# Ranks of edges by a key histogram and a table look-up in place of comparison passes, in a four-layer GNN kernel

## The edit

- **Histogram.** A key is split into `hi = key >> 7` (79 values) and `lo = key & 127`. DVE builds one-hot rows of both for all 2,500 edges (125 x 20 x 79 and 125 x 20 x 128, for `dst` and `src`) ahead of step 0 (`dve_digits`), and PE multiplies them, 20 matmuls for each key into a 79 x 128 count of every key (`pe_histogram`, in step 0 behind the second hidden part). Running sums along a row on DVE, and over the rows by a small matmul (`pe_rows_before`), give how many keys are smaller. The four numbers of each key (smaller and equal, for `dst` and `src`) go into a table of 10,112 rows of 16 bytes in DRAM (`dve_key_table`, stored by SP).
- **Look-up.** POOL fetches the rows of the table for each of the 40 tiles of edge keys with indirect DMAs, ten at the end of each of steps 0 to 3 (`pool_look_up`).
- **Passes.** All 140 `sign_pass` instructions go. The 40 `count_pass` instructions stay, but tile t covers only the first 125 x (t + 1) keys, and all run in steps 1 to 3: tiles 0 to 11, 12 to 16, 17 to 19.
- **Records.** `LOOP_END` is 14: steps 4 to 13 in the loop, 14 to 23 unrolled. `dve_records` (four copies and sums fewer than before) runs in step 14, the scatters ten at the end of each of steps 14 to 17, `sp_records` in step 3, `sp_records_back` in step 17, `dve_records_back` at the end of step 18.
- **First loads.** xT(0), W1r, constants, key columns, digits, W2r, x(0), one bias row and the small weights first; then step 0's xT(1); behind it the rest of the bias rows, P(0), and `sp_second_loads`: x(1), the `dst` key row, weights, the table's store behind its wait, the `src` key row, the mask. POOL starts on the one bias row.

```diff
-        LOOP_END = NG - 4
-        COUNTED = {s: (2 * s - 2, 2 * s - 1) for s in range(1, 4)}
+        LOOP_END = NG - 6
+        COUNTED = {1: range(0, 12), 2: range(12, 17), 3: range(17, ET)}
...
+        def sp_second_loads(sp):
+            sp_rows(sp, 1, 1)
+            sp.dma_start(keys_f[0].bitcast(I32), keys[0].partition_broadcast(P)).then_inc(keys_in, 16)
...
+            sp.wait_ge(counts, TABLE)
+            sp.dma_start(key_table.rearrange("(h l) q -> h l q", l=LO), tab).then_inc(tab_put, 16)
+            sp.dma_start(keys_f[1].bitcast(I32), keys[1].partition_broadcast(P)).then_inc(keys_in, 16)
+            sp.dma_start(ones[:, :], earlier_in).then_inc(keys_in, 16)
...
+        def pe_histogram(pe):
+            for q in range(2):
+                pe.wait_ge(counts, ONEHOT + q + 1)
+                for t in range(ET):
+                    i = nc.tensor.matmul(bank[6 + q][0:HI_N, 0:LO], onehot_hi[q][:, t, :], onehot_lo[q][:, t, :],
+                                         start=t == 0, stop=t == ET - 1)
+                i.then_inc(hist_ps, 1)
...
+        def pe_rows_before(pe):
+            pe.wait_ge(hist_in, 16 * 3)
+            pe.wait_ge(counts, RUNNING + 2)
+            nc.tensor.matmul(bank[6][0:HI_N, 256:258], later_m, hist_to[:, :, LO - 1], start=True,
+                             stop=True).then_inc(hist_ps, 1)
+            pe.wait_ge(counts, BEFORE)
...
+            for q in range(2):
+                nc.vector.tensor_tensor(onehot_hi[q], spread(digits[:, 0:HI_N], ET),
+                                        b3(kd[:, 0, q * ET:(q + 1) * ET], HI_N), ALU.is_equal)
+                nc.vector.tensor_tensor(onehot_lo[q], spread(digits, ET), b3(kd[:, 1, q * ET:(q + 1) * ET], LO),
+                                        ALU.is_equal).then_inc(counts, 1)
...
+        def pool_look_up(pool, lo, hi):
+            pool.wait_ge(tab_put, 16)
+            for n in range(lo, hi):
+                q, t = divmod(n, ET)
+                nc.gpsimd.indirect_dma_start(out=found[:, q, t, :], out_offset=None, in_=key_table,
+                                             in_offset=bass.IndirectOffsetOnAxis(ap=kci[:, n:n + 1], axis=0),
+                                             bounds_check=HI_N * LO - 1, oob_is_err=True).then_inc(looked_up, 16)
...
-            def sign_pass(q):
-
-                todo = counted(s)
-                for n, t in enumerate(todo):
...
                 for n, t in enumerate(todo):
-                    dve.wait_ge(counts, 2 * todo[0] + (len(todo) * q + n + 1))
+                    m = (t + 1) * P
+                    dve.wait_ge(counts, KEYS + 2 * todo[0] + (len(todo) * q + n))
                     nc.vector.scalar_tensor_tensor(
-                        junk_v, keys_f[q], key_of(own_key, q, t), earlier[:, bass.ds(E - t * P, E)],
-                        ALU.is_equal, ALU.mult, accum_out=key_of(cnt3, 3 * q + 1, t)).then_inc(counts, 1)
+                        junk_v[:, 0:m], keys_f[q][:, 0:m], key_of(own_key, q, t), earlier[:, E - t * P:E + P],
+                        ALU.is_equal, ALU.mult, accum_out=dups[:, q, t:t + 1]).then_inc(counts, 1)
...
-            if isinstance(s, int) and s == NG - 2:
+            if isinstance(s, int) and s == LOOP_END:
                 dve_records(dve, c)
...
-        RECORDS = {NG - 2: (0, 24), NG - 1: (24, 2 * ET)}
+        RECORDS = {LOOP_END + k: (10 * k, 10 * k + 10) for k in range(4)}
...
+                if isinstance(s, int) and s == LAG["C"]:
+                    sp_records(sp)
+                    sp.dma_start(w32s[:, :], w32).then_inc(s_w1, 16)
+                if isinstance(s, int) and s == LOOP_END + 3:
+                    sp_records_back(sp)
                 if isinstance(s, int) and s == NG:
-                    sp_records_back(sp)
                     sp.dma_start(W1l, w_l1).then_inc(w0_in, 16)
...
-                    if s == NG:
+                    if s == LOOP_END + 4:
                         dve_records_back(dve, c)
...
                 if isinstance(s, int):
+                    if s < LAG["S"]:
+                        pool_look_up(pool, 10 * s, 10 * s + 10)
                     if s in RECORDS:
                         pool_records(pool, *RECORDS[s])
```

More of the change, by code:

```diff
@@ L39 @@
 FAR = 1 << 20
+LO = 128
+HI_N = -(-N // LO)
 NEG = -1e30
@@ L93, in gnn_kernel @@
         earlier = at(34249, [1250], P).bitcast(mybir.dt.uint8)
+        onehot_hi = [at(14336 + 1580 * q, [ET, HI_N], P) for q in range(2)]
+        onehot_lo = [at(17496 + 2560 * q, [ET, LO], P) for q in range(2)]
+        hist = at(22616, [2, LO], HI_N)
+        hist_to = at(22872, [2, LO], HI_N)
+        tab = at(23128, [LO, 4], HI_N)
+        digits, later_m = at(23640, [LO], P), at(23768, [HI_N], HI_N)
+        kd = at(23848, [2, 2 * ET], P)
         w2x4 = at(35499, [2, D])
@@ L236, in sp_tables @@
             for table, rows4, done in ((Pt, PB, A["p_put"]), (Zt, Z[par], A["z_put"])):
+                if table is Zt and isinstance(s, int) and s == 0:
+                    sp_second_loads(sp)
                 if table is Pt:
@@ new lines, in dve_key_table @@
+        def dve_key_table(dve):
+            for q in range(2):
+                dve.wait_ge(hist_ps, q + 1)
+                nc.vector.tensor_copy(hist[:, q, :], bank[6 + q][0:HI_N, 0:LO]).then_inc(counts, 1)
+            for q in range(2):
+                dve.wait_ge(counts, HIST + q + 1)
+                nc.vector.tensor_tensor_scan(hist_to[:, q, :], hist[:, q, :], hist[:, q, :], 0.0, ALU.add,
+                                             ALU.max).then_inc(counts, 1)
+            for q in range(2):
+                nc.vector.tensor_copy(tab[:, :, 2 * q + 1], hist[:, q, :])
+            dve.wait_ge(hist_ps, 3)
+            nc.vector.tensor_copy(kd[0:HI_N, 0, 0:2], bank[6][0:HI_N, 256:258]).then_inc(counts, 1)
+            dve.wait_ge(counts, BEFORE)
+            for q in range(2):
+                i = nc.vector.scalar_tensor_tensor(tab[:, :, 2 * q], hist_to[:, q, :], kd[0:HI_N, 0, q:q + 1],
+                                                   hist[:, q, :], ALU.add, ALU.subtract)
+            i.then_inc(counts, 1)
@@ L413, in hidden_rows @@
                                          ACT.Identity).then_inc(NT_sb, 1)
-            def sign_pass(q):
-                todo = counted(s)
-                for n, t in enumerate(todo):
[L419 to L426, removed]
-                    nc.scalar.activation(junk_s, keys_f[theirs], ACT.Sign, bias=bias,
-                                         accum_out=dst).then_inc(signs, 1)
             if isinstance(s, int) and s == BUILD0:
@@ L2783, in step @@
                     sp_cols(sp, s + 1)
+                if isinstance(s, int) and s == 0:
+                    sp.dma_start(rowv[:, R_LN1G:R_END, :], rows[R_LN1G:R_END].partition_broadcast(P)).then_inc(s_rows, 16)
                 if isinstance(s, int) and s == W_STEP + 2:
```

151 lines of the change are left out of this document (74 added, 77 removed).

## The computation

```python
def sage_conv(x, edge_index, W_l, b_l, W_r):
    src, dst = (edge_index[0], edge_index[1])
    msgs = x[src]
    agg = jax.ops.segment_sum(msgs, dst, num_segments=x.shape[0])
    cnt = jax.ops.segment_sum(jnp.ones((msgs.shape[0],), x.dtype), dst, num_segments=x.shape[0])
    agg = agg / jnp.maximum(cnt, 1.0)[:, None]
    return agg @ W_l.T + b_l + x @ W_r.T
...
edge_index = jnp.stack([src, dst])
x = _layernorm(x + L0(x, edge_index, ...))                          # two sage_conv with a relu between
x = _layernorm(x + L1(x, ..., edge_weight, src, dst, 10))           # ten sparse steps among 256 nodes' edges
x = _layernorm(x + L2(x, src, dst, ...))                            # attention over edges, then a small FFN
x = _layernorm(x + L3(x, edge_attr_4, edge_attr_32, edge_index, ...))  # gated messages, irreps of 128 + 3 x 128
```

## Baseline

| | us |
|---|---|
| median of 3 runs | 2887.01 (2886.3 to 2891.79) |
| span of the profiled execution | 2882.7 |
| PE busy | 2308.6 (80%) |
| DVE busy | 1836.2 (64%) |
| ACT busy | 1343.9 (47%) |
| POOL busy | 1132.3 (39%) |

### Its profile

The page is one execution under the profiler, slowest core; times in us unless marked ns, Lnnn a source line. Parts: engine busy times, 40 slices in busy tenths (PEclk is TensorE's granted clock), DMA queues, the critical chain, the costliest instruction groups (busy, mean ns, idle before and its releaser), DMA issues.

```text
span 2882.7 us, 29729 instructions
## 1 busy us (share of the span) xinstructions
PE 2308.6 (80%) x9540; PEld 1205.2 (42%) x9540; DVE 1836.2 (64%) x3774; ACT 1343.9 (47%) x2015; POOL 1132.3 (39%) x829
## 2 busy tenths in 40 slices
PE   5789999999999857999336666647999888398886
PEld 2345555555555534545122121113444554154465
DVE  2369889898989884244664433462666849647753
ACT  2799888888887343121053322331211122256544
POOL 1254454545454874330345565532110201134222
PEclk8899999999999969999758988977989698599888
DMA  6223333333334236433565645662111212223221
GB/s 203 91 71 100 114 96 113 99 117 89 113 102 127 70 89 148 131 100 111 164 176 152 174 132 143 174 184 91 43 48 39 58 29 58 65 76 81 55 55 51
DMA packets 212759, 297.91 MB, mean 103 GB/s; under 512 B 98580, under 2 KB 98950, under 8 KB 211257
## 3 DMA queue, kind: packets, MB, share of 16 engines
q1 hardware_dynamic: 107696, 213.63, 24.7%
q0 software_dynamic: 104960, 82.99, 11.7%
HBM read 171.39 MB, written 160.48 MB: 115 GB/s over the span
## 4 chain that ended last, share of the span: by engine, by line
PE 41%; DVE 23%; issue 11%; ACT 10%; POOL 6%; DMA 6%; SPq 2%; DVEq 0%; POOLq 0%; ACTq 0%; another core or an unknown queue 0%
PE bank L1883 8%; PE bank L875 7%; POOL arena L1476 4%; ACT RD L427 3%; PE bank L2478 3%; DVE st L544 3%; PE bank L291 2%; PE bank L855 2%; POOL arena L967 2%; PE bank L292 2%; DMA arena<-y_table,ids 2%; PE bank L2361 2%; ACT arena L486 2%; DMA x_table<-arena 2%; PE bank L284 2%
## 5 line engine op out<-in xcount | busy, mean ns | idle before, releaser
L967 POOL DMA_INDIRECT arena<-x_table,idd x120 | 151.0, 1259 | 649.6 <-DVE arena L2148 155.6
L284 PE MATMUL bank<-arena 128*125 128x512 f32 x640 | 290.3, 608 | 40.1 <-DMA arena<-x_cols 22.6
L1883 PE MATMUL bank<-arena 128*125 128x512 f32 x640 | 297.1, 619 | 1.4 <-DVE Md L2102 0.7
L1476 POOL DMA_INDIRECT arena<-y_table,ids x180 | 231.8, 1288 | 150.6 <-DMA y_table<-arena 98.5
L685 POOL TENSOR_TENSOR arena<-arena,rowv 125x512 f32<-125x512 f32 x80 | 106.4, 1364 | 462.2 <-PE bank L292 167.0
L1530 PE MATMUL bank<-arena 125*125 125x512 f32 x360 | 204.4, 699 | 102.5 <-DMA arena<-y_table,ids 94.4
L300 PE MATMUL bank<-arena 128*125 128x512 f32 x640 | 278.8, 593 | 1.3 <-ACT arena L404 1.3
L1704 DVE SCALAR_TENSOR_TENSOR arena<-arena,v,bank 125x512 f32<-125x512 f32 x180 | 134.3, 746 | 189.7 <-PE bank L1530 174.7
L883 ACT ACTIVATE arena<-bank 128x500 f32<-128x500 f32 (+1 forms) x210 | 114.8, 589 | 295.1 <-PE bank L827 148.9
L1581 ACT ACTIVATE bank<-arena 125x512 f32<-125x512 f32 x180 | 107.6, 600 | 264.9 <-DVE arena L1704 252.6
L875 PE MATMUL bank<-arena 128*125 128x512 f32 x480 | 208.7, 593 | 0.0
(11 more groups left out here) (393 smaller groups left out, 4750.2 us busy)
## 6 DMA issues: line engine op xcount, KB each, us to landing
y_table<-arena SPq DMA_DIRECT2D x36, 896.0 KB
p_table<-arena SPq DMA_DIRECT2D x25, 896.0 KB
z_table<-arena SPq DMA_DIRECT2D x25, 896.0 KB
x_table<-arena SPq DMA_DIRECT2D x25, 896.0 KB
arena<-x_cols SPq DMA_DIRECT2D x20, 1000.0 KB, 6.1
arena<-x SPq DMA_DIRECT2D x20, 896.0 KB
out<-arena SPq DMA_DIRECT2D x20, 896.0 KB
x_by_src<-arena SPq DMA_DIRECT2D x5, 896.0 KB
```

The lines of the kernel that those rows point to most:

```text
L284: i = nc.tensor.matmul(b[0:P, :], xT[:, k, j * P:(j + 1) * P], W1r[:, k, :], start=k == 0, stop=k == KC - 1)
L967: nc.gpsimd.indirect_dma_start(out=dst, out_offset=None, in_=table, in_offset=bass.IndirectOffsetOnAxis(ap=idx, axis=0), bounds_check=limi ...
L1476: nc.gpsimd.indirect_dma_start(out=V1[0:P, t, :], out_offset=None, in_=Yd[i % 2], in_offset=bass.IndirectOffsetOnAxis(ap=ids[:, 2, t:t + 1 ...
L1883: i = nc.tensor.matmul(b[0:P, :], fT[:, k, j * P:(j + 1) * P], W[:, k, :], start=k == 0, stop=k == KC - 1)
```

## Forecast, written ahead of the run

PE, DVE and ACT nearly full in the loop; PE's 45.9 us of a 48.15 us step, its wait due to a DVE loop. Gains 5.2 + 25.3 + 6.8 + 7.1 = 44.4: span 2838.3, median 2843 us, range 2814 to 2875.

## Measured

The edit saved 1.7% of the run time.

The changed kernel took 2847.36 us (median of 4 runs, 2829.35 to 2852.76) against 2888.47 us before (median of 4): **faster by some 41 us**, 1.4%. The ratio estimated over the runs is 0.9834 with an interval of 0.98 to 0.9867, so the gain is clear, and at most 2%. Forecast were 2843, with 2814 to 2875.

The account below looks back on a forecast made before the run.

Parts of the forecast that it names:

- Start to step 4: Node phase up to PE's first gate of step 4: 225.6 us against 230.8, gain 5.2, with DVE ending last.
- lock: Rival: each POOL addition beside a DVE pass holds DVE for its whole 1.23 us; +13, 2856 us; chance 0.10.
- port stalls: Rival: long DVE stalls follow each of eight POOL look-up and scatter blocks, 14.3 us a block; 2934 us; chance 0.09.
- Steps 4 to 18: Fourteen node-phase intervals: without a count pass PE's 45.9 us sets the step, not 48.17; gain 25.3 us.
- Steps 18 to 20: End of node phase: records and scatters leave; gain 6.8 us in steps 18 and 19, 7.1 in step 20.
- At nothing: Parts priced at zero: POOL's look-ups, 17.5 us a step in 23.5 free; SP's record loads and read-back; edge phases unchanged.
- The step stays 48.2: Rival: in the loop, PE's wait for ACT's L404 comes of another chain than the pass; 2874 us; chance 0.15.
- Early keys: Rival: at the start, keys land by 63 and POOL's additions miss the passes; 29 us less, 2814; chance 0.20.

Follow-up runs that it names:

- the second experiment: Changed kernel with two DVE passes of 2,500 keys back in each loop step, the second between the two pairs of z tiles: 2871.26 us.

## Afterwards

### Why the prediction was right, and where its steps were not

**The time** was right: 2843 forecast, 2847 measured; 44.4 us forecast up to step 21, 42.4 measured. That the median came within 5 us owes something to luck: the four runs are 23 us apart, and the profiled span, for which the sum was made, is 12.4 us above its 2838.3, with 10.3 of them behind the node phase. The sum's terms were within some 3 us each, but some for other reasons than I gave.

*Start to step 4* (5.2 forecast, 2.9 measured). The steps held: PE began step 1 at 50.7 (52), the 40 histogram matmuls took 8.9 us (9; the bounds were counted wrong, since the trace has two rows for each of these matmuls as for those at 65.50, and a quarter of 0.54 for 80 rows is 10.7 and not 5), the keys came at 73.4 (74), and the passes of step 1 ran from 76.4 to 117.5, 41.1 us (26.6 + 12). DVE does bind there. That the slowing comes as 1 us for each of twelve additions was wrong in its form: one pass was held for 10.2 us by eight additions, and L701 for 5.4 more, which my sum did not have. Here the rivals "lock" and "port stalls" were partly true. Step 1's norms ended at 129.6 and not at 123.7. Steps 2 and 3 took 99.2 us in place of the 101.9 of the sum, which made up for a part; DVE's waits there shrank to 0.9 us, as forecast.

*Steps 4 to 18* (25.3, 22.3). The floor was right: PE's own work, 45.41 us by the new trace, 45.9 by subtraction. The way to it was not. "ACT's passes are no part of that loop" and "the ACT time set free is worth nothing here" are refuted: with DVE's passes in place ACT's cost 1.8 us a step (47.88 against 46.07), and DVE's alone only 0.66. "Without a count pass DVE's loop is 2.8 us shorter" was right in size only since both went together. I had read the rows behind the pass and not the wait for ACT just ahead of it, nor asked what the other engine would do with the slack. That the term missed by no more than 3.0 us is luck in part, since its errors go both ways: the floor is lower by 14 x 0.49 = 6.9, while steps 14 to 17 cost 9.9 above it where my sum had 6.5, and steps 4 and 5 cost 6.5, for which it had nothing.

*Steps 18 to 20* (13.9, 17.2). Right in size, wrong in what it stands for: the 10.6 us that leave these steps come back in steps 14 to 17 (9.6 in this profile). The gain of placing the records earlier is nothing; the rest of the 17.2 is not told apart by these runs.

*At nothing.* That POOL's look-ups fit into its free time was wrong for step 0's block: it ended at 81.8, and POOL's additions of step 1 stood behind it. It was wrong for step 3's too, behind which DVE was held in step 4. Moving the blocks, scatters with them, took 14 us off.

*The rivals.* "The step stays 48.2" fell. "Port stalls" named the right mechanism with the wrong price: six of the eight blocks were followed by DVE operations of 4.6 to 11.5 us, about 45 us of holding in all, which is 5.6 a block and not 14.3; the point of 8.4 us a block was not reached. "Early keys" fell. As to the Trainium skill's page "SBUF — State Buffer", section "SBUF: two separate sides", by which the port pair is an exclusive lock and the later instruction waits: the trace agrees in that the 11.49 us pass beside L738 and L745 waited, and shows more, since DVE did not get its turn between POOL's additions but only behind the last of eight.

### What to carry to other kernels

Time set free on one engine is not to be priced from that engine's waits alone: two engines can each fit into the same slack and miss it together, so the price of either depends on whether the other is still there (here 0 and 0.66 us apart, 2.47 together). Work that is taken out of a loop and put at the front is paid where the front is bound; here spreading it again was worth 24.7 us at step 21's gate, where the whole change had brought 42.4. A block of DMAs on POOL costs not at its own place but where POOL's next tensor operations then fall: put it where POOL would wait anyway (14.1 us here). And before a difference of a microsecond between two placements is put down to the place, look for a row whose own time has changed: here one small operation explained it all.

### What the runs showed of the hardware that was not expected

Behind a block of its DMAs POOL's additions (L738's four, then L745's four) kept a DVE instruction waiting from its start to behind the last of them: 11.49 us in place of 1.3, 5.56 and 4.76 in place of some 0.2, and 8.02 in step 4. Small operations on 4 elements a partition are held like long ones.

That the additions follow one another without a gap is not enough for it. Where POOL's additions wait for a semaphore each (L691 before, four in 9.71 us), DVE's passes and they took turns. But in a loop step of the changed kernel L738's four additions have no gap either, and DVE's small operations came through between them:

```profile
545.44 4.98 POOL L738 TENSOR_TENSOR arena<-arena,rowv 125x512 f32<-125x512 f32 x4
```

```profile
548.02 1.19 DVE L704 SCALAR_TENSOR_TENSOR sr<-dd,mv 125x4 f32<-125x4 f32 x1
```

L704 ended with the addition under way, as L713 did in the second experiment. What decides between one addition and all of them was not found.
